# Recommendation tower on one core: the last step runs its hot lots and first side first, and finishes that side on its own

## The edit

Only the last step is changed. Its five hot lots are all visited before the second side's second group, its first side's Gram products, triangle, pair transposes and all three layers are done for 128 samples between the transposes of the second side's groups, and the second side's follow at the end, again for 128 samples. The layers get a range of sides (`part` to `upto`) and a count of earlier halves (`done`); the loop of TensorE ends one step earlier and the last step is written out; the output of the last step is stored in two halves.

```diff
--- before.py
+++ after.py
@@ -86,17 +86,24 @@
     PER_STEP = [BANK.count(k) for k in range(NT)]
     COLD_PER_STEP = [sum(BANK[n] == k for n, v in enumerate(VISITS) if v[0] == "cold") for k in range(NT)]
 
+
+    LAST_VISITS = [v for v in VISITS if v[1] == 0] + [v for v in VISITS if v[1] == 1]
+
+    def visits(i):
+        return LAST_VISITS if isinstance(i, int) and i == STEPS - 1 else VISITS
+
     def visit(i, what, side, q):
 
-        n = VISITS.index((what, side, q))
+        n = visits(i).index((what, side, q))
         k = BANK[n]
         return k, i * PER_STEP[k] + BANK[:n].count(k)
 
     def cold_filled(i, side, q):
 
-        n = VISITS.index(("cold", side, q))
+        order = visits(i)
+        n = order.index(("cold", side, q))
         k = BANK[n]
-        return k, i * COLD_PER_STEP[k] + sum(BANK[m] == k for m in range(n + 1) if VISITS[m][0] == "cold")
+        return k, i * COLD_PER_STEP[k] + sum(BANK[m] == k for m in range(n + 1) if order[m][0] == "cold")
 
     ctx = ExitStack()
     with ctx:
@@ -257,9 +264,14 @@
                 if i > 1:
                     store(i - 2)
             store(STEPS - 2)
-            store(STEPS - 1)
-            for k in range(2):
-                sp.wait_ge(y_stored[k], STEPS // 2 * 16)
+            last = STEPS - 1
+            for side in range(SIDES):
+                sp.wait_ge(y_taken, last + side + 1)
+                at = last * SB + side * P
+                sp.dma_start(out[at:at + P, :].rearrange("b a -> a b"), y_row[:, last % 2, side * P:(side + 1) * P])\
+                  .then_inc(y_stored[last % 2], 16)
+            sp.wait_ge(y_stored[0], STEPS // 2 * 16)
+            sp.wait_ge(y_stored[1], (STEPS // 2 + 1) * 16)
 
         @block.gpsimd
         def _(pool):
@@ -323,9 +335,7 @@
 
             def products(i, side):
 
-                upto = VISITS.index(("cold", 0, 4) if side == 0 else ("cold", 1, 4))
-                if side == 0:
-                    upto = VISITS.index(("hot", 0, NL - 1))
+                upto = visits(i).index(("hot", 0, NL - 1) if side == 0 else ("cold", 1, NG - 1))
                 for k in range(NT):
                     pe.wait_ge(bankT_free[k], i * PER_STEP[k] + BANK[:upto + 1].count(k))
                 x = featT[side]
@@ -340,37 +350,42 @@
 
                 pe.wait_ge(pairs_ready, i * SIDES + (side + 1))
                 if side == 1:
-                    wait(pe, y_taken, i)
+                    wait(pe, y_taken, STEPS if isinstance(i, int) and i == STEPS - 1 else i)
                 for c in range(C):
                     last = nc.tensor.transpose(bankH[side][:, c * P:(c + 1) * P], pairs[side][:, c * P:(c + 1) * P],
                                                ident[:, :])
                 last.then_inc(pairsT_full, 1)
 
-            def layer1(i, m):
+            def layer1(i, m, part=0, upto=SIDES, done=0):
+
+                b = slice(part * P, upto * P)
                 if m == 0:
-                    pe.wait_ge(pairsT_ready, i * SIDES + SIDES)
-                    pe.wait_ge(denseT_ready, i + 1)
-                o, w = hidden1_at(m), slice(m * P, (m + 1) * P)
-                nc.tensor.matmul(o, wd[:, w], denseT[:, :], start=True, stop=False)
+                    pe.wait_ge(pairsT_ready, i * SIDES + upto)
+                    pe.wait_ge(denseT_ready, i * SIDES + upto)
+                o, w = hidden1_at(m)[:, b], slice(m * P, (m + 1) * P)
+                nc.tensor.matmul(o, wd[:, w], denseT[:, b], start=True, stop=False)
                 for c in range(C):
-                    last = nc.tensor.matmul(o, wp[:, c, w], pairsT[:, c, :], start=False, stop=c == C - 1)
+                    last = nc.tensor.matmul(o, wp[:, c, w], pairsT[:, c, b], start=False, stop=c == C - 1)
                 if m % 2:
                     last.then_inc(hid1_full, 1)
 
-            def layer2(i):
+            def layer2(i, part=0, upto=SIDES, done=0):
+
+                b = slice(part * P, upto * P)
                 for m in range(M2):
                     w = slice(m * P, (m + 1) * P)
                     for c in range(M1):
                         if m == 0 and c % 2 == 0:
-                            pe.wait_ge(hid1_ready, i * 2 + (c // 2 + 1))
-                        last = nc.tensor.matmul(hidden2_at(m), w2s[:, c, w], hid1[:, c, :],
+                            pe.wait_ge(hid1_ready, i * 2 + (done * 2 + c // 2 + 1))
+                        last = nc.tensor.matmul(hidden2_at(m)[:, b], w2s[:, c, w], hid1[:, c, b],
                                                 start=c == 0, stop=c == M1 - 1)
                 last.then_inc(hid2_full, 1)
 
-            def layer3(i):
-                pe.wait_ge(hid2_ready, i + 1)
+            def layer3(i, part=0, upto=SIDES, done=0):
+                b = slice(part * P, upto * P)
+                pe.wait_ge(hid2_ready, i + (done + 1))
                 for c in range(M2):
-                    last = nc.tensor.matmul(bankH[1][0:1, 0:SB], w3s[:, c:c + 1], hid2[:, c, :],
+                    last = nc.tensor.matmul(bankH[1][0:1, b], w3s[:, c:c + 1], hid2[:, c, b],
                                             start=c == 0, stop=c == M2 - 1)
                 last.then_inc(y_full, 1)
 
@@ -408,6 +423,45 @@
                     layer3(b)
                 products(i, 1)
 
+            def last_step(i):
+
+                b = i - 1
+                transpose_group(i, 0, 0)
+                hot_lot(i, 0)
+                transpose_group(i, 0, 1)
+                hot_lot(i, 1)
+                transpose_group(i, 0, 2)
+                transpose_pairs(b, 0)
+                transpose_pairs(b, 1)
+                hot_lot(i, 2)
+                transpose_group(i, 0, 3)
+                layer1(b, 0)
+                layer1(b, 1)
+                transpose_group(i, 0, 4)
+                hot_lot(i, 3)
+                layer1(b, 2)
+                layer1(b, 3)
+                hot_lot(i, 4)
+                transpose_group(i, 1, 0)
+                layer2(b)
+                products(i, 0)
+                transpose_group(i, 1, 1)
+                layer3(b)
+                transpose_pairs(i, 0)
+                transpose_group(i, 1, 2)
+                for m in range(M1):
+                    layer1(i, m, 0, 1)
+                layer2(i, 0, 1)
+                transpose_group(i, 1, 3)
+                layer3(i, 0, 1)
+                transpose_group(i, 1, 4)
+                products(i, 1)
+                transpose_pairs(i, 1)
+                for m in range(M1):
+                    layer1(i, m, 1, 2, 1)
+                layer2(i, 1, 2, 1)
+                layer3(i, 1, 2, 1)
+
             for side in range(SIDES):
                 pe.wait_ge(slack_ready, side + 1)
             pe.wait_ge(ident_ready, 1)
@@ -415,15 +469,9 @@
             pe.wait_ge(small_loaded, SMALL * 16)
             pe.wait_ge(wd_ready, 1)
             step(1)
-            with pe.Fori(2, STEPS) as i:
+            with pe.Fori(2, STEPS - 1) as i:
                 step(i)
-            last = STEPS - 1
-            transpose_pairs(last, 0)
-            transpose_pairs(last, 1)
-            for m in range(M1):
-                layer1(last, m)
-            layer2(last)
-            layer3(last)
+            last_step(STEPS - 1)
 
         @block.scalar
         def _(act):
@@ -457,33 +505,36 @@
                     k, before = visit(i, "cold", side, 0)
                     act.wait_ge(bankT_free[k], before + 1)
                     last = nc.scalar.copy(denseT[:, side * P:(side + 1) * P], by_sample(side)[:, :, 0])
-                last.then_inc(denseT_ready, 1)
+                    last.then_inc(denseT_ready, 1)
 
             def copy_pairs(i, side):
                 act.wait_ge(pairsT_full, i * SIDES + (side + 1))
                 nc.scalar.copy(pairsT[:, :, side * P:(side + 1) * P],
                                bankH[side][:, 0:C * P].rearrange("p (c b) -> p c b", b=P)).then_inc(pairsT_ready, 1)
 
-            def hidden1(i, half):
-                act.wait_ge(hid1_full, i * 2 + (half + 1))
+            def hidden1(i, half, part=0, upto=SIDES, done=0):
+                b = slice(part * P, upto * P)
+                act.wait_ge(hid1_full, i * 2 + done * 2 + half + 1)
                 for m in (2 * half, 2 * half + 1):
-                    last = nc.scalar.activation(hid1[:, m, :], hidden1_at(m), ACT.Relu, bias=b1s[:, m:m + 1])
+                    last = nc.scalar.activation(hid1[:, m, b], hidden1_at(m)[:, b], ACT.Relu, bias=b1s[:, m:m + 1])
                 last.then_inc(hid1_ready, 1)
 
-            def hidden2(i):
-                act.wait_ge(hid2_full, i + 1)
+            def hidden2(i, part=0, upto=SIDES, done=0):
+                b = slice(part * P, upto * P)
+                act.wait_ge(hid2_full, i + done + 1)
                 for m in range(M2):
-                    last = nc.scalar.activation(hid2[:, m, :], hidden2_at(m), ACT.Relu, bias=b2s[:, m:m + 1])
```

(56 more changed lines are left out.)

## What the kernel has to compute

```python
e = jnp.stack([tbl_0[ids[:, 0]], ..., tbl_25[ids[:, 25]]], axis=1)
combined = jnp.concatenate([dense[:, None, :], e], axis=1)             # (2048, 27, 128)
interactions = jnp.einsum('bnd,bmd->bnm', combined, combined)
z = jnp.concatenate([dense, interactions[:, TRIU_I, TRIU_J]], axis=1)  # 351 pairs
h = jnp.concatenate([z, dense], axis=1)                                # (2048, 607)
h = jnp.maximum(h @ W_top1 + b_top1, 0.0)                              # 512
h = jnp.maximum(h @ W_top2 + b_top2, 0.0)                              # 256
y = h @ W_top3                                                         # 1
```

## Where the time went without the edit

| what | value |
|---|---|
| time, median of 3 runs | 409.11 us (407.59 to 409.93) |
| time of the profiled execution | 411.92 us |
| its span in the profile | 410.1 us |
| PE busy | 333.5 us (81%) |
| POOL busy | 293.2 us (71%) |
| ACT busy | 164.6 us (40%) |
| DVE busy | 168.4 us (41%) |
| share of the chain that ended last | POOL 41%, PE 25%, issue 16%, DMA 12%, ACT 4% |

### One profiled run, no edit

How to read it: one execution, slowest core, us unless ns; L and a number is a source line. 1 busy time by engine, 2 the same in 40 slices (tenths; PEclk the granted TensorE clock), 3 DMA queues, 4 the chain that set the end, 5 groups by cost and what they waited for, 6 DMA issues and landing times.

```text
span 410.1 us, 13340 instructions
## 1 busy us (share of the span) xinstructions
PE 333.5 (81%) x5920; PEld 299.9 (73%) x5920; DVE 168.4 (41%) x492; ACT 164.6 (40%) x257; POOL 293.2 (71%) x296
## 2 busy tenths in 40 slices
PE   0257576799977988598998989898998888899877
PEld 0156565788957987587978987798878877888764
DVE  0526564263415713364245614571357331650110
ACT  1352273155423454135533564344424641355411
POOL 6787777777777777777777777777777777777200
PEclk9986868699989999899999999999999998999989
DMA  4558651333124231232314331333133321121000
GB/s 130 193 177 229 196 160 52 81 109 84 48 59 111 79 84 47 60 104 78 85 49 110 77 83 51 97 83 84 51 84 102 84 51 51 51 51 51 26 1 0
DMA packets 19515, 34.91 MB, mean 85 GB/s; under 512 B 6064, under 2 KB 10296, under 8 KB 19488
## 3 DMA queue, kind: packets, MB, share of 16 engines
q0 software_dynamic: 9216, 18.89, 17.8%
q1 hardware_dynamic: 10272, 15.66, 13.1%
HBM read 34.52 MB, written 0.01 MB: 84 GB/s over the span
## 4 chain that ended last, share of the span: by engine, by line
POOL 41%; PE 25%; issue 16%; DMA 12%; ACT 4%; SPq 1%; DVE 1%; POOLq 0%; DVEq 0%
POOL rows L285 41%; DMA arena<-in_tbl 11%; PE bankT L308 10%; PE gram L335 5%; PE bankH L356 4%; PE bankH L366 2%; PE bankT L321 2%; ACT featT L450 2%; PE bankH L354 1%; ACT featT L441 1%; PE bankH L373 1%; ACT arena L470 1%; DMA rows<-in_tbl,idx 1%; ACT table_high L433 1%; SPq L210 0%
## 5 line engine op out<-in xcount | busy, mean ns | idle before, releaser
L285 POOL DMA_INDIRECT rows<-in_tbl,idx x288 | 292.3, 1015 | 89.2 <-issue 87.2
L568 DVE TENSOR_SCALAR onehot<-ids_wide,row_no 125x512 fp32r<-125x512 int32 (+1 forms) x336 | 127.0, 445 | 107.6 <-PE bankT L308 102.2
L308 PE MATMUL bankT<-onehot,table_high 125*128 125x256 f32 x528 | 140.7, 303 | 26.1 <-ACT featT L450 7.9
L308 PE MATMUL bankT<-onehot,table_low 125*128 125x256 f32 x528 | 136.4, 295 | 0.0
L308 PEld LDWEIGHTS bankT<-onehot,table_high 125*128 125x128 f32 x528 | 107.9, 204 | 32.2 <-issue 23.7
L441 ACT COPY featT<-bankT 128x512 f32<-128x512 f32 (+1 forms) x80 | 91.3, 1183 | 44.1 <-PE bankT L321 44.1
L308 PEld LDWEIGHTS bankT<-onehot,table_low 125*128 125x128 f32 x528 | 107.9, 204 | 0.0
L335 PE MATMUL gram<-featT 128*32 128x26 f32 x4096 | 57.4, 200 | 17.5 <-issue 13.9
L450 ACT COPY featT<-bankT 128x256 f32<-128x256 f32 (+1 forms) x80 | 39.0, 604 | 79.5 <-PE bankT L308 79.5
L321 PE MATMUL bankT<-ident,rows 128*128 128x128 f32 x304 | 47.8, 286 | 28.0 <-DMA rows<-in_dense 15.6
L335 PEld LDWEIGHTS gram<-featT 128*32 128x32 f32 x4096 | 49.4, 115 | 26.8 <-issue 24.6
(11 more groups left out here) (20 smaller groups left out, 69.2 us busy)
## 6 DMA issues: line engine op xcount, KB each, us to landing
ids_wide<-in_hot_ids SPq DMA_DIRECT2D x24, 256.0 KB, 3.5
rows<-in_tbl,idx POOLq DMA_INDIRECT x288, 2.6
arena<-in_tbl SPq DMA_DIRECT2D x7, 500.0 KB
ids_wide<-in_hot_ids SPq DMA_DIRECT2D x16, 128.0 KB, 3.4
rows<-in_dense SPq DMA_DIRECT2D x16, 64.0 KB, 2.1
wp<-in_w_pairs SPq DMA_DIRECT2D x1, 768.0 KB, 9.2
arena<-in_tbl SPq DMA_DIRECT2D x1, 625.0 KB
w2s<-in_w SPq DMA_DIRECT2D x1, 512.0 KB, 8.7
```

The costliest lines, as they stand in the source:

```text
L285: nc.gpsimd.indirect_dma_start(rows[side][:, slot, :], None, cold[slot - 1][:, :], bass.IndirectOffsetOnAxis(ap=idx[:, i * SIDES + side, s ...
L308: last = nc.tensor.matmul(o, table[h][x][0:R, c, :], onehot[n % RING][0:R, at:at + SB], start=not begun, stop=c == CH[h] - 1 and x == 1, s ...
L568: last = nc.vector.tensor_scalar(onehot[n % RING][0:R, m * width:(m + 1) * width], ids_wide[0:R, h0:h1, :].rearrange("p h b -> p (h b)"), ...
```

## Forecast, written ahead of the run

GpSimd's gathers were to bound the kernel until 384.5 us, then TensorE and hand-overs. Last transposes at 392.6 us plus the tail gave 408.4 us of span, up to 1.9 more for the clock; predicted 408.6 us, range 405.0 to 412.0.

## On the chip

The kernel now needs 2.3% more time.

The changed kernel takes 418.25 us (median of 4 runs, 417.20 to 419.08) against 408.74 us for the kernel before in the same measurements (4 runs, 407.59 to 409.93): the ratio is 1.0231, with a 95% interval of 1.0189 to 1.0273. It is 9.5 us slower.

The account below looks back on a forecast made before the run.

Parts of the forecast that it names:

- the price of the products: In the last step on TensorE, each side's Gram products were put at 2.2 us, one side's moved ahead.
- the forecast 408.4 us of span: The span's end, summed from the last group's transposes at about 392.6 us through result and store, before any clock loss.
- clock term: In the tail after the triangle's wait, the granted clock falls again as in the trace before; up to 1.9 us added.
- TensorE is full while the second side is gathered: From 364 to 383 us TensorE is busy for 17.89 of 19 us, so work moved there is not free.
- the moved work delays the last transposes: First-side work, the previous step's third layer and new waits delay the last group's transposes from 384.5 to about 392.6 us.
- The forecast's half of the layers: Half of the three layers' 52 matmuls, at 0.2 us each, leaves the tail: about 5.5 us.
- a second drop of the clock during the first side's layers: New first-side waits drop the clock while its layers run, and the time ends at 411.5 us; slower had chance 0.24.
- the new order alone gives back what it gains: The tail is shorter but starts later, so the gain is nearly given back: span 408.4 to 410.3 against 410.1 us.

## Looking back

### Why the prediction was wrong

**The main cause.** The change takes TensorE's last step out of its loop, and that alone, in the old order, costs 8.6 of the 9.5 us (417.34 us against 408.74). In the loop, the instructions of the last step were already on the core from the passes before. Written out, they run once and have to be brought in blocks of 256. A Gram product of 256 matmuls and 256 weight loads is two blocks that are used up in 2.3 us, while the kernel before, in its first step, went on only every 3.8 to 4.0 us with a new block; so TensorE stands still for 2.1 us in each of the last step's two products. When the old order, written out, ran these products as short loops, with the same matmuls from half the instructions, the gaps were gone and it took 411.79 us instead of 417.34.

The second part is the clock: behind the idle time the granted clock is near half (1.2 of 2.4 GHz), in the changed kernel for 7.0 us where it was 3.6 us before. Why that stretch is longer is not shown. The gaps alone do not do it: in both orders, with short loops and without a gap, it was still 6.6 us.

The instruction queue's packets fit such blocks. In the trace after, stretches of half a microsecond from 382.0 and from 398.0 us:

```profile
q8 instruction: 1, 0.02, 14.0%
...
q8 instruction: 1, 0.02, 14.7%
```

A packet moves there, and the products go on 2.2 to 2.7 us and 2.4 to 2.9 us later (384.69 and 400.86 us). The packets also follow the length of TensorE's code. With the loop counted once, that is 4440 recorded instructions and 17 packets before, and 6024 and 24 after. The old order written out has 5920; the new and the old order with short loops have 5512 and 5408:

```profile
q8 instruction: 23, 0.38, 0.4%
...
q8 instruction: 22, 0.36, 0.4%
...
q8 instruction: 21, 0.34, 0.3%
```

That is a packet for every 250 to 261 instructions in all five. The Trainium skill's page Runtime: NRT & Kernel Launch, section Instruction fetch mechanics, says that an engine's instructions are refilled in blocks of 16 KiB, 256 instructions, and that the next block is fetched while the current one runs. The trace agrees: 0.39 MB in 24 packets are 16 KB each, and in the first step of the kernel before the gaps come every 256 instructions. The section also holds the fetch for mostly hidden, and written-out code for the better choice; these runs show the opposite for instructions as short as these.

**The step that failed** is the price of the products. The prediction moved one side's Gram products ahead and left the other side's at the end, and put 2.2 us for each, from the row of the kernel before that shows 2.32 us. That row is the loop's last pass over code that was already there. The new place is code on its first pass, and there the products took 4.9 and 4.7 us. The trace before had the right price: eight "issue" gaps of 1.2 to 2.2 us in the products of its first three steps and none later. The page's group line said so too, with 13.9 us of idle time before the products put down to "issue". With the measured 4.9 and 4.7 us in place of 2.2 and 2.2, the forecast 408.4 us of span become 413.6, and with a clock term of 3.1 us (below) 416.7; the measured span is 417.3.

**What else was said, point by point.**

- That TensorE is full while the second side is gathered, so that the moved work delays the last transposes: right. TensorE is busy for 16.20 of 16.20 us from 364.0, and the last transposes start at 395.65 us; 392.6 was forecast, and the first side's products took 2.7 us more than their 2.2, of which 2.11 are the gap. (The forecast's half of the layers, 26 matmuls of 0.2 us, is 5.2 us and not 5.5; that changes little.)
- That the clock would cost up to 1.9 us: too small. 6.39 us of work at 0.52 lose about 3.1 us (6.39 x 0.48, an estimate from that stretch's row). Ahead of the fall TensorE had the gap (2.09 us), a wait for the last copy (1.01 us) and the wait for the triangle (2.09 us); without the gap, with short loops, the clock still fell for 6.6 us.
- That a second drop of the clock during the first side's layers would be the worst case: it did not come; the clock is 1.00 from 385.1 to 395.9 us.
- That the new order alone gives back what it gains: right in kind. With the last step written out in both orders the new one costs 0.9 us (418.25 against 417.34), with the products run as short loops in both 1.3 us (413.10 against 411.79); forecast was 0.5 us less than the kernel before. These are differences of medians of 4 to 10 runs whose ranges overlap, so only "no gain" is shown, not the tenths.

**What stays open.** With the gaps gone, the old order written out still takes 2.5 us more than the loop (ratio 1.0061). In its trace, of the longest of ten executions, the two products with their short loops take 2.4 us more than in the kernel before (7.7 against 5.3 us), the first of them at half the clock; what is the loops' and what the clock's was not taken apart. In the new order the short loops took away 5.2 us, and only 2.9 us of that lie in the traces behind the start of the products. How much the lower clock costs by itself was read from the stretches, not tested by holding the clock up. The new order with its code already on the core was not run, since the two orders are different code.

### What to carry to other kernels

Peeling one step off a loop turns code that is already on the core into code that is fetched, and where a run of short instructions (here 512 in 2.3 us) is longer than a block of 256, the engine can stand still for the next block (here 2.1 us in each product). Price peeled code by the first pass in the trace, not by the last one; "issue" gaps that stand only in the first passes are the sign. Moving work around need not remove a gap: with the first side's products split around a layer it came back at the edge of a block in front of that layer, and the time stayed (418.64 against 418.25 us).

### What the runs showed of the hardware

- A loop body of some 1,480 recorded instructions (5920 matmuls and as many weight loads over 8 steps) runs again without fetching: the passes after the loop's first one have no gap in the products, and q8 moved no packet after 200 us in the trace before.
- It looks as if only about one block is ready ahead. With the first side's products split around a layer, a gap of 1.79 us came one block (128 matmuls with their weight loads) behind the edge that the count of instructions gives, although the slower instructions ahead of that edge left time for more. In the trace after, the queue moved a packet between 375 and 376 us and the next only between 382.0 and 382.5 us.
- In the old order written out, the end is 8.2 us longer with 4.3 us of gaps in it: the granted clock stood at 0.50 to 0.65 for most of 386.0 to 403.8 us, through products, transposes and half of the first layer. Without gaps, with short loops, it was low for 6.6 us behind the products, and for the first of them too (0.50 from 383.8 to 387.1 us, behind a wait of 1.88 us for the last rows).
